# One eight-core kernel: weight rounding of the third MLP moved into the multi-level attention, the phase memory's order of work changed

## The edit

In the phase memory, the squares of the two waves times x are replaced by x squared, since their sum is that; VectorE multiplies x by the waves before it weights them; the rests of pieces 0 to 3 are taken by VectorE between the steps of the end, the rests of 4 and 5 with the highs of 7 and 8 in the norm behind it, and those of 6 to 8 by the pool engine in the first MLP. The third MLP's weights come in two raw buffers during the levels and are rounded, high and rest, by the pool engine alone. The levels' tiles share memory to make room (`rates` and `ctx` lie in the bank sums). The blanks and ones of the stacks, and the selection matrices, are written in other stages.

```diff
 
@@ -227,7 +227,8 @@
 PIECE = 2 * 3 * P
 EARLY = 3
 FIRST = 1
-LATEST = 3
+ROUNDING = 2
+LATEST, EARLIEST = 2, 6
 
 
 class Weights:
@@ -242,8 +243,8 @@
         self.rows = k.sb("rows", [P, FROM_PE * P + experts], BF16, stack=stack)
         self.whole = False
 
-    def room(self, stack):
-        self.raw = self.k.sb("raw_weights", [P, self.pieces, PIECE], stack=stack)
+    def room(self, stack, pieces=None):
+        self.raw = self.k.sb("raw_weights", [P, pieces or self.pieces, PIECE], stack=stack)
 
     def part(self, n):
         return slice(n * PIECE, (n + 1) * PIECE)
@@ -264,7 +265,7 @@
 
     def low_by_dve(self, n):
 
-        return n >= self.pieces - LATEST if self.early else n >= EARLY and n % 2 == 1
+        return n < EARLIEST if self.early else n >= EARLY and n % 2 == 1
 
     def high_signal(self, n):
...
         same = [m for m in range(self.pieces) if self.high_by_dve(m) == self.high_by_dve(n)]
@@ -292,6 +293,33 @@
         low, count = self.low_signal(n)
         pe.wait_ge(low.sem, low.at(count))
 
+    def bring(self, sp, rows):
+        sp.dma_start(self.rows[:, :], rows).then_inc(self.k.count_of("rows_in").sem, 16)
+        for n in range(self.pieces):
+            if n >= ROUNDING:
+                low = self.k.count_of("weights_low")
+                sp.wait_ge(low.sem, low.at(n - ROUNDING + 1))
+            sp.dma_start(self.raw[:, n % ROUNDING, :], self.source[:, self.part(n)]).then_inc(self.k.count_of(f"weights_in_{n}").sem, 16)
+        rows_in = self.k.count_of("rows_in")
+        sp.wait_ge(rows_in.sem, rows_in.at(1))
+
+    def split(self, pool):
+        high, low = self.k.count_of("weights_high"), self.k.count_of("weights_low")
+        for n in range(self.pieces):
+            self.arrived(pool, n)
+            raw, part = self.raw[:, n % ROUNDING, :], self.part(n)
+            pool.tensor_copy(self.hi[:, part], raw).then_inc(high.sem, 1)
+            pool.wait_ge(high.sem, high.at(n + 1))
+            pool.tensor_tensor(self.lo[:, part], raw, self.hi[:, part].bitcast(F32), ALU.subtract).then_inc(low.sem, 1)
+
+    def is_split(self):
+        for n in range(self.pieces):
+            self.k.count_of(f"weights_in_{n}").advance(1)
+        self.k.count_of("weights_high").advance(self.pieces)
+        self.k.count_of("weights_low").advance(self.pieces)
+        self.k.count_of("rows_in").advance(1)
+        self.whole = True
+
     def parts(self, tile):
 
         first = tile * P
@@ -301,6 +329,12 @@
     def first_high(self, dve):
         for n in range(FIRST):
             self.round_high(dve, n)
+
+    def rest_in_norm(self, dve):
+        for n in range(self.pieces - LATEST, self.pieces):
+            self.round_high(dve, n)
+        for n in range(4, EARLIEST):
+            self.take_rest(dve, n)
 
     def first_rests(self, pool):
         for n in range(FIRST):
@@ -328,7 +362,8 @@
     sig = k.count_of
     blocks = width // P
     w_hi, w_lo, rows, tiles = weights.hi, weights.lo, weights.rows, weights.tiles
-    cutting = not weights.whole
+    cutting = not weights.whole and not weights.early
+    left = list(range(EARLIEST, weights.pieces)) if weights.early and not weights.whole else []
     logits = routing[:, 0:blocks * experts].rearrange("p (t n) -> p t n", n=experts)
     turned_rows = routing[:, BANK // 2:BANK // 2 + width // 2].bitcast(BF16)
     BEFORE, LAG, RING = 2, 4, 5
@@ -370,7 +405,7 @@
             def _(pe):
                 def up(j):
                     bank = j % 2
-                    if cutting:
+                    if cutting or j // 2 in left:
                         weights.wait_rest(pe, j // 2)
 
                     pe.wait_ge(sig("silu_up").sem, sig("silu_up").at(j - 1))
@@ -556,6 +591,8 @@
                     piece = j // 2 + EARLY
                     if cutting and j % 2 == 0 and piece < weights.pieces and not weights.low_by_dve(piece):
                         weights.take_rest(pool, piece)
+                    if j in range(1, 2 * len(left), 2):
+                        weights.take_rest(pool, left[j // 2])
 
             @block.sync
             def _(sp):
@@ -568,7 +605,7 @@
                         sp.wait_ge(sig("weighted").sem, sig("weighted").at(j - ROW_RING + 1))
                     for lo_unit, hi_unit, e in weights.parts(j):
                         sp.dma_start(row_ring[lo_unit:hi_unit, slot_of[j], :], rows_dram[e:e + 1, :].to_broadcast([hi_unit - lo_unit, width])).then_inc(sig(f"expert_row_in_{slot_of[j]}").sem, 16)
-        if cutting:
+        if cutting or left:
             weights.cut()
         for name, n in (("gate_up", 2 * tiles), ("routed_rows", FROM_PE), ("expert_rows_product", 1), ("expert_rows", 1), ("silu", tiles), ("silu_up", weights.routed), ("weighted", tiles), ("h_hi", tiles), ("h_lo", tiles - 1), ("h_lo_dve", 1),
...
         act.wait_ge(reduced.sem, reduced.at(1))
         act.activation(self.size[:, :], self.phi[:, :], ACT.Abs).then_inc(self.k.count_of("sines").sem, 1)
 
-    def offsets(self, pool, between):
+    def offsets(self, pool):
 
         sig = self.k.count_of
         for f in range(4):
             last = pool.tensor_scalar(self.gains[:, f, :], self.k.mean_of_4[:, :], self.vec("ln_g", f), 1.0, ALU.mult, ALU.mult)
         last.then_inc(sig("gains_spread").sem, 1)
-        between()
         pool.wait_ge(sig("phase_reduced").sem, sig("phase_reduced").at(1))
         pool.tensor_scalar(self.offset[:, :], self.phi[:, :], self.vec("b_q"), 1 / TWO_PI, ALU.add, ALU.mult).then_inc(sig("offset_turns").sem, 1)
 
@@ -676,6 +712,11 @@
                         return last
 
                     k.keep_warm(pe, ps[:, 5, :], 8)
+                    pe.wait_ge(sig("sigmoids").sem, sig("sigmoids").at(1))
+                    pe.wait_ge(sig("angle_reduced").sem, sig("angle_reduced").at(1))
+                    pe.wait_ge(sig("squared").sem, sig("squared").at(1))
+                    for b, cols in enumerate(CHUNKS):
+                        pe.matmul(var_ps[b], k.mean_of_4[:, :], squares[:, 0, cols], start=True, stop=False)
                     pe.wait_ge(sig("weights_centred").sem, sig("weights_centred").at(1))
                     for n, f in enumerate((1, 0)):
                         pe.wait_ge(sig("waved").sem, sig("waved").at(n + 1))
@@ -683,17 +724,13 @@
                             pe.matmul(mean_ps[b], k.mean_of_4[:, :], context[:, f, cols], start=(n == 0), stop=False)
                         for b in range(NC):
                             hidden_products(f, b)
-                    for n, f in enumerate((1, 0)):
-                        pe.wait_ge(sig("squared").sem, sig("squared").at(n + 1))
-                        for b, cols in enumerate(CHUNKS):
-                            pe.matmul(var_ps[b], k.mean_of_4[:, :], squares[:, f, cols], start=(n == 0), stop=False)
                     for b, cols in enumerate(CHUNKS):
                         for f in (2, 3):
                             pe.wait_ge(sig("retrieved").sem, sig("retrieved").at(b * 2 + f - 1))
                             last = pe.matmul(mean_ps[b], k.mean_of_4[:, :], context[:, f, cols], start=False, stop=(f == 3))
                         last.then_inc(sig("context_mean").sem, 1)
                         for f in (2, 3):
-                            pe.wait_ge(sig("squared").sem, sig("squared").at(b * 2 + f + 1))
+                            pe.wait_ge(sig("squared").sem, sig("squared").at(b * 2 + f))
                             pe.matmul(var_ps[b], k.mean_of_4[:, :], squares[:, f, cols], start=False, stop=False)
                         pe.wait_ge(sig("mean_squared").sem, sig("mean_squared").at(b + 1))
                         pe.matmul(var_ps[b], k.minus_mean[:, :], mean_squares[:, cols], start=False, stop=True).then_inc(sig("variance").sem, 1)
@@ -715,6 +752,8 @@
                         act.activation(squares[:, f, cols], context[:, f, cols], ACT.Square).then_inc(sig("squared").sem, 1)
 
                     self.phase_sizes(act)
+                    act.activation(squares[:, 0, :], x[:, :], ACT.Square).then_inc(sig("squared").sem, 1)
+                    weights.round_high(act, 0)
                     act.wait_ge(sig("magnitude_product").sem, sig("magnitude_product").at(1))
                     act.activation(self.rate[:, :], m_ps, ACT.Sigmoid, bias=vec("b_mag")).then_inc(sig("sigmoids").sem, 1)
                     act.activation(sin, self.phi[:, :], ACT.Sin).then_inc(sines.sem, 1)
@@ -733,10 +772,7 @@
                     for b, cols in enumerate(CHUNKS):
                         act.wait_ge(sig("logs").sem, sig("logs").at(b + 1))
                         act.activation(self.inv[:, cols], self.inv[:, cols], ACT.Exp, scale=-0.5, bias=k.log_magnitude[:, 0:1]).then_inc(sig("rstd").sem, 1)
-                    for n, f in enumerate((1, 0)):
-                        act.wait_ge(sig("waved").sem, sig("waved").at(n + 1))
-                        square(f, slice(0, S))
-                    for n in range(3):
```

(122 more changed lines are left out.)

12 lines of the change are left out of this document (6 added, 6 removed).

## What the kernel has to compute

```python
x = L0_attn_a_x                                  # 4 sequences x 512 tokens x 128
x = x + phase_memory(layernorm(x))               # _L0_attn_a_ref
x = x + mlp0(layernorm(x))                       # _L0_ffn_ref, 16 experts, top 4, and a shared one
x = x + rope_attention(layernorm(x))             # _L0_attn_b_ref, 16 heads
x = x + mlp0(layernorm(x))                       # same weights again
x = x + level_attention(layernorm(x))            # _L1_attn_a_ref, 4 levels: 512, 256, 128, 64 tokens
x = x + mlp1(layernorm(x))                       # _L1_ffn_ref, 8 experts, top 2: the "third MLP"
x = x + time_and_channel_mix(layernorm(x))       # _L1_attn_b_ref
x = x + mlp1(layernorm(x))                       # the "fourth MLP"

# phase memory, the part that the change touches
context = concatenate([x * cos_phi, x * sin_phi, retrieved_r, retrieved_i], axis=-1)
mu = mean(context); var = mean((context - mu) ** 2)
h = (context - mu) / sqrt(var + 1e-05) * ln_g + ln_b
out = gelu(h @ W1.T + b1) @ W2.T + b2
```

## Baseline

| | before |
|---|---|
| device time, median of 3 runs | 507.27 us (505.54 to 512.12) |
| profiled execution, device time | 502.88 us |
| profiled execution, span of the slowest core | 501.1 us |
| spans of the 8 cores | 484.1 to 501.1 us |
| mean granted TensorE clock, by core | 0.904 to 0.957 |
| busy in the span: TensorE, VectorE, ScalarE, pool engine | 437.4, 322.7, 270.1, 164.8 us |
| TensorE's weight loads | 273.1 us |
| DMA | 27.36 MB |

### Profiler output for the unedited kernel

How to read it: one execution, slowest core, us unless ns; L and a number is a source line. 1 busy time by engine, 2 the same in 40 slices (tenths; PEclk the granted TensorE clock), 3 DMA queues, 4 the chain that set the end, 5 groups by cost and what they waited for, 6 DMA issues and landing times. The chain is left out here.

```text
span 501.1 us, 7019 instructions; the slowest of 8 cores (484.1 to 501.1 us)
## 1 busy us (share of the span) xinstructions
PE 437.4 (87%) x2450; PEld 273.1 (54%) x2450; DVE 322.7 (64%) x616; ACT 270.1 (54%) x443; POOL 164.8 (33%) x148
## 2 busy tenths in 40 slices
PE   5796999988999979996999999999768887848787
PEld 2484568644444346873556556443346665525586
DVE  4887469548996056862777574631368897674566
ACT  3665555532588655563457464566355645415455
POOL 3138267540000015762000000000247887350265
PEclk9898899999999999998999565589989999877999
DMA  7900063010000005702000000000546330200043
GB/s 172 314 14 1 0 165 91 4 40 0 1 1 2 1 1 107 148 0 101 0 1 3 0 1 1 1 0 1 205 159 164 107 103 0 70 1 0 11 121 72
DMA packets 13827, 27.36 MB, mean 55 GB/s; under 512 B 1840, under 2 KB 4664, under 8 KB 13664
## 3 DMA queue, kind: packets, MB, share of 16 engines
q1 hardware_dynamic: 13792, 26.91, 19.0%
HBM read 26.69 MB, written 0.22 MB: 54 GB/s over the span
## 5 line engine op out<-in xcount | busy, mean ns | idle before, releaser
L555 POOL TENSOR_TENSOR hl<-hw,hh 128x512 fp32r<-128x512 f32 (+1 forms) x76 | 102.9, 1374 | 51.8 <-ACT hh L457 51.8
L1418 DVE TENSOR_REDUCE peak<-ps 128x1 f32<-128x512 f32 (+3 forms) x152 | 94.5, 676 | 33.1 <-PE ps L1136 32.7
L1328 ACT ACTIVATE probs<-ps 128x1024 f32<-128x1024 f32 (+1 forms) x76 | 76.4, 1012 | 22.2 <-PE ps L1175 21.3
L289 POOL TENSOR_TENSOR w_lo<-raw_weights,w_hi 128x768 fp32r<-128x768 f32 x13 | 25.7, 1995 | 140.0 <-DVE w_hi L281 121.7
L457 ACT ACTIVATE hh<-hw 128x512 fp32r<-128x512 f32 (+1 forms) x80 | 45.7, 571 | 42.6 <-DVE hw L520 41.4
L520 DVE TENSOR_TENSOR hw<-hw,row_ring 128x512 f32<-128x512 f32 (+1 forms) x60 | 57.7, 961 | 6.6 <-DMA row_ring<-expert_rows 4.5
L1199 PE MATMUL ps<-probs,spread 128*32 128x256 f32 (+2 forms) x640 | 57.0, 442 | 1.3 <-ACT probs L1328 1.1
L508 DVE TENSOR_TENSOR hw<-sg,u_ps 128x512 f32<-128x512 f32 (+1 forms) x80 | 48.3, 608 | 11.8 <-PE u_ps L391 7.6
L437 ACT ACTIVATE sg<-g_ps 128x512 f32<-128x512 f32 (+1 forms) x80 | 42.3, 531 | 19.1 <-PE g_ps L391 18.5
L1136 PE MATMUL ps<-keys,queries 32*128 32x512 f32 (+3 forms) x192 | 50.0, 489 | 2.4 <-DVE peak L1418 2.1
L1175 PE MATMUL ps<-queries,keys 32*128 32x512 f32 (+3 forms) x192 | 43.5, 488 | 0.0
(11 more groups left out here) (299 smaller groups left out, 775.8 us busy)
## 6 DMA issues: line engine op xcount, KB each, us to landing
row_ring<-expert_rows SPq DMA_DIRECT2D x37, 256.0 KB, 4.3
raw_weights<-in_mlp SPq DMA_DIRECT2D x20, 384.0 KB, 8.2
row_ring<-expert_rows SPq DMA_DIRECT2D x17, 128.0 KB, 4.1
mats_levels<-in_mats_levels SPq DMA_DIRECT2D x1, 1216.0 KB, 6.5
mats_mixing<-in_mats_mixing SPq DMA_DIRECT2D x1, 832.0 KB, 5.1
mats_first<-in_mats_first SPq DMA_DIRECT2D x1, 768.0 KB, 7.0
row_ring<-expert_rows SPq DMA_DIRECT2D x3, 192.0 KB, 3.0
picked_bf<-in_picks SPq DMA_DIRECT2D x1, 512.0 KB, 11.7
```

The source lines that it names most:

```text
L555: pool.tensor_tensor(hl[:, slot, :], hw[:, slot, :], hh[:, slot, :].bitcast(F32), ALU.subtract).then_inc(sig("h_lo").sem, 1)
L1328: act.activation(probs[0:tile, step % RINGS, :, 0:used], ps[0:tile, at:at + 2, 0:used], ACT.Exp, scale=SOFTMAX_SCALE).then_inc(sig("probs" ...
L1418: dve.tensor_reduce(to, of, AX.X, ALU.max).then_inc(sig("peak_found").sem, 1)
```

## Expected

TensorE was taken to bound the kernel where fed (87% busy), with the change acting on two places where it is not. Terms 3.5 + 1 - 0.5 + 5 + 5 - 1 = 13 us, from 507.3 to 494.3; predicted 494.5 us, range 487 to 503.

## Measured

| | before | after |
|---|---|---|
| device time, median (range), runs | 506.4 us (502.41 to 512.12), 4 | 483.44 us (477.82 to 529.66), 4 |
| ratio after to before | | 0.95, 95% interval 0.936 to 0.964 |
| profiled execution: device time, span | 502.88, 501.1 us | 485.08, 483.3 us |
| spans of the 8 cores in it | 484.1 to 501.1 us | 463.3 to 483.3 us |

A forecast was written before the change was run, and what follows sets the result against it.

The forecast's parts named there:

- the tile loop of the third MLP: Third MLP's tile loop: TensorE busy 11.05 of 12.5 us, so 1.45 us idle in each of four stretches; 5 us counted.
- Third MLP, forecast 10 us: Third MLP: 4 us back from the routing wait, 1 us at the norm's end and 5 us in the tile loop.
- Phase memory, forecast 3.5 us: Phase memory: additions to X stop waiting 3.2 us for weight work and half the waves' variance products go; 3.5 us saved.
- The 0.8 us charged: Phase memory: two of VectorE's four rests delay the second half of the hidden products by about 0.8 us.
- the removed squares of the waves: Phase memory: half of the waves' variance products go and the rest no longer wait for ScalarE's squares; within the 3.5 us.
- First MLP, forecast 0.5 us lost: First MLP: rests moved there cost the pool engine about 6 us where it has room; 0.5 us lost.
- 1 us won ahead of it: Ahead of the first MLP's norm: a shorter idle time saves 1 us more.
- Levels, forecast 1 us lost: Levels: 22 operations, an estimated 29 us, fit on the idle pool engine beside 110 us; 1 us charged for contention.
- The rival: Levels: VectorE's reductions stretch beside the pool engine, growing by about 30 us to 524 us; slower by over 2%: 0.06.
- less clock for a denser program: Levels: clock was 0.50 for some 50 us on one core; a denser program may get less, widening the range upwards.

## Afterwards

### Why the prediction was right in direction and too small

The measured gain is about 23 us (506.4 to 483.4, ratio 0.95, 0.936 to 0.964); 13 us were forecast, with a range of 487 to 503. **The main cause** is that the third MLP no longer cuts its own weights: its stage takes 58.6 us instead of 70.9 (core medians), and with that part of the change alone 58.7. The second cause is the phase memory, which ends at 40.6 us instead of 47.2. The forecast had both causes and sized both too small. Two steps failed: the tile loop of the third MLP was put at 5 us and gave 6.6, and in the phase memory the order of VectorE's work, which the sum does not have at all, brought the last products forward together with the removed squares, by 2.95 us where about 1 was counted.

- *Third MLP, forecast 10 us, measured 12.3.* The mechanism was right. Forecast were 1 us for the norm, 4 for the routing, 5 for the tile loop; measured are 1.4, then 2.7 ahead of the routing transposes and 1.5 from there to the first down product, and 6.6 in the loop. The loop was the mis-sized term: TensorE's idle time, read as 1.45 us in each of four stretches of 12.5 us, is 5.8 us, of which the forecast counted 5. VectorE was the fullest engine beside TensorE, 44.2 of the loop's 50.5 us. Subtractions put back on the pool engine, with nobody waiting for them, returned 5.4 us; put back on VectorE, with one copy, 1.7; on both 9.5. So most of the cost was the two engines' weight work, not the waits for weights. Part of it came by way of the clock, which the forecast did not have in this stage: wherever the pool engine's work was in it, every core was granted half the clock for at least 3.4 us, an estimated 1.7 us for a busy TensorE, and after the change none was. The last 2.8 us, ScalarE's roundings, the waits for pieces and the loads, were not separated.
- *Phase memory, forecast 3.5 us, measured 6.6, in two halves.* The first half was right: the additions to X were said to wait 3.2 us behind weight work, counted from the end of the last products. On core 6 the stage closed 4.06 us behind that end before and 0.52 after, 3.5 us won. The 0.8 us charged for VectorE's rests delaying the hidden products did not come: VectorE was done with the first two at 35.24 us and then waited 1.10 us for TensorE. The rest of the sum, about 1 us, was for the removed squares of the waves and their products on TensorE. That step failed: the last products start 2.95 us earlier. With the squares put back, the stage ended at the same 39.8 to 40.3 us on cores at full clock, and 1 to 2 us later on cores that spent 3.4 or 10.2 us of it at half the clock, as every core did in the kernel before. What the sum left out is that VectorE now multiplies x by the waves before it weights them: with that order undone and the squares still out, 1.1 us came back at full clock and 1.3 on the cores with 3.4 us at half.
- *First MLP, forecast 0.5 us lost against 1 us won ahead of it, measured 0.3 won for the whole stage.* Both halves were larger. The norm, from the last write of X to the rounding of x, went from 7.0 us to 5.5 (core medians), and all of it is the clock: before the change the one core at full clock took 5.51 us too, those with 3.4 us at half the clock 7.0, those with 6.8 us 8.2 to 8.4. On core 6 TensorE had waited 4.37 us ahead of it, and 0.83 after. The rest of the stage went from 43.3 to 45.8 us, five times the loss that was charged. The pool engine there takes three rests more, and TensorE's waits for its rests of the hidden rows went from 0.6 to 2.6 us in all; no run takes these three rests out alone. The 0.3 us leans on two cores of the kernel before that were granted 0.81 of the clock there; against the run with the third MLP's part alone, 50.4 us, the 51.3 are 0.9 lost.
- *Levels, forecast 1 us lost.* The 22 operations, put at 29 us, took 0.82 us for a rounding and 1.82 for a rest, 29.2 in all. Their stage shows no loss clear of its spread: medians of 113.7 and 114.5 us, with ranges of 21 and 16 us within one execution. That spread goes with the time at half the clock. Five pairs of cores, before and after, spent the same time at half the clock in the levels (0, 3.4, 13.7, 17.1 and 37.5 us), and there the stage changed by 0.3, -0.6, 0.9, 0.8 and 0.1 us. So at most about 1 us was lost, as forecast. The rival, that VectorE's reductions would stretch and the time reach 524 us, did not come true: their median is 681 ns with and without the pool engine's work, and their longest 694. They read from PSUM. The Trainium skill, page "SBUF — State Buffer", section "Who interferes with whom", says that a VectorE instruction with two SBUF inputs, or a cast in a two-port mode, shuts out a pool engine instruction that reads SBUF or is shut out by it, and that a reduction never contends. The traces agree: beside a rest of the weights a cast of 32 columns took 1.71 us instead of 0.18, and a reduction of the same size 0.18.

*What stays open.* Phase memory, first, second and third MLP and mixing together fell by 18.0 us, core medians of whole spans by about 20 over the runs, the device time by 23 to 25. The device time is the slowest core's, and in the levels a core is granted half the clock for anything between nothing and some 55 us, differently on each core and in each execution. That lengthens them from 108 to 128 us. The forecast feared less clock for a denser program; in the profiled executions it was 0 to 55 us at half the clock before and 0 to 41 after. So the remaining 3 to 5 us may be luck or a better clock, and four runs cannot tell. For the same reason the rest of the change without the third MLP's part, 6.9 us by its stages, gave a ratio of 0.998 (0.990 to 1.005), and medians of all executions 4.8 us apart.

### What to carry to other kernels

Work that an idle engine can do is best placed where the other engines read PSUM, not where VectorE works from SBUF to SBUF: the rounding that cost 12 us in an MLP cost about 1 us at most in an attention, where VectorE's reductions read PSUM. There nobody waits for it either, and VectorE has more room (busy 5.9 to 11.3 of 12.5 us in the stretches shown, against 10.7 in the third MLP's before); the runs do not separate these from the first. When TensorE is late for a chunk, look first at the order in which VectorE feeds it; removing TensorE's work may give nothing, as it did here on the cores at full clock. A wait that goes takes the lower clock behind it along: the norm of the first MLP became 1.5 us shorter although VectorE has more weight work in it than before. And where the slowest of several cores sets the time, size a change by stages on all cores: a gain of 7 us was plain in the stages, and ten runs of the whole gave a ratio of 0.998.

### What the runs showed of the hardware

- A write-only operation of the pool engine holds VectorE too. Before the change, a tensor_scalar of 512 columns took 3.49 us beside four blanks; after it 0.43 us. Core 6 before, then core 6 after:

```profile
10.44 3.83 POOL L948 MEMSET spread<- 128x2176 f32 x4
...
11.07 3.49 DVE L616 TENSOR_SCALAR phi<-phi 128x512 f32<-128x512 f32 x1
```

```profile
11.37 0.43 DVE L653 TENSOR_SCALAR phi<-phi 128x512 f32<-128x512 f32 x1
```

  The stage behind began only 0.34 us earlier for it (15.35 instead of 15.69 us), so this was nearly off the path.
- The granted clock fell to its lower level, 1.2 of 2.4 GHz, for whole stretches in which TensorE was busy 12.50 of 12.50 us, in the levels, where most products use 32 of the 128 rows or columns, and on other cores of the same execution it did not.
